# FFN attention: outputs formed already turned, probabilities divided before, and the mask and maximum moved between engines

## The chip, the cores and the metric

The kernel runs on one core of a Trainium2 chip. The metric is the device time of the execution in microseconds. Before the change it is 2437.93, the median of 3 runs (2436.02 to 2438.91). TensorE (PE) multiplies, VectorE (DVE), ScalarE (ACT) and GpSimd (POOL) work elementwise, SyncE (SP) issues most transfers of the stage looked at here.

## The reference, cut to what matters

The model is an FFN block, a 16-head attention over 1024 tokens and the same FFN block again, with layer norms and residual sums between them. The "FFN" block holds two layers of a windowed attention with a gated MLP behind it; this attention is what the change touches. For each of B = 4 batch rows, 1024 tokens, 8 heads of 64:

```python
sim = jnp.einsum('bhwid,bhwjd->bhwij', bq, bk)        # windows of 64 queries, 128 keys
mask = (i < j) | (i > j + WINDOW) | (j == -1)
sim = jnp.where(mask, -jnp.finfo(sim.dtype).max, sim)
attn = jax.nn.softmax(sim, axis=-1)
out = jnp.einsum('bhwij,bhwjd->bhwid', attn, bv)
x = x + o @ wo                                        # then norm, w1, gelu gate, w2
```

## The kernel before

`ffn_phase` runs twice (before and after the big attention). It goes through 16 tiles, 8 tiles of 128 tokens for each of 2 layers; a tile holds the same 128 tokens of all four batch rows, and most steps work on one batch row b at a time: 128 tokens as partitions, 8 heads x 128 keys = 1024 columns.

The five engines each run their own list of steps (`turn`, one in each engine's block), and `turns` calls it so that three tiles are in work at once: n is in its attention, f is in projection, norm and MLP, x is being started. A turn has four quarters. In a quarter, roughly, b of tile n goes through scores and softmax, b - 1 through transposed probabilities and outputs, and a later b is projected and rotated. The order on each engine is fixed by hand, and an instruction that waits holds up all that stands behind it on its engine. There are 14 full turns (n, f and x all present) in each phase, with a filling turn before them and an emptying one after.

The steps of one b, with their lines:

- `project_qk` (TensorE, L492), `squares` (ScalarE, L676), `rotate` (VectorE, L829 and L834), `sums` (L840), `add` and `clip` (GpSimd, L956, L962), `norms` (ScalarE, L690, L693), `normalise` (GpSimd, L968): q and k with rotary tables, normalised.
- `turn_qk` (TensorE, 8 transposes, L507), `evict_qk` (ScalarE, L701), `scores` (TensorE): first two bfloat16 matmuls put the mask into the two banks (L515), then 16 small matmuls add q times k (L522).
- `maximum` (VectorE): a reduce from PSUM gives minus the maximum per head (L845), then the same engine adds it to the scores while it moves them to `rot` in SBUF (L849). `exponentials` (ScalarE, L706), in place.
- `turn_probs` (TensorE, 8 transposes, L532), `evict_probs` (ScalarE, L711), `outputs` (TensorE, 16 matmuls, L543): the stationary operand is the transposed probabilities, the moving one is 64 columns of v and a column of ones, which gives the sums of the exponentials.
- `divide` (VectorE, L857 reciprocal, L860 multiply), `turn_outputs` (TensorE, 4 transposes, L552), `evict_outputs` (ScalarE, L717).

Once per tile come `project_out` (L559), `add_attention` (VectorE, a copy of four columns L869 and a sum L872), `centre`, `variance`, `deviation`, `scale_centred`, three times `gated` (L580, L582), `gelu` (ScalarE, L739, with a table load before and after) and `gate` (VectorE, L882), `project_down` (L589) and `add_gated` (L889, and L895 in the second layer). SP issues the transfers that copy keys and values between the windows of neighbouring tiles (`keep_keys`, `keep_values`, `mix`).

PSUM banks 2 and 3 belong to even b, 4 and 5 to odd b, and each holds in turn the transposed q and k, the scores, the transposed probabilities and the outputs of its b. `turn_qk(n, b)` therefore waits for `evict_outputs` of b - 2:

```python
pe.wait_ge(k_ready, n.cur(b))
pe.wait_ge(ot_evicted, n.cur(b) - 2)
```

## Time and profile before

| | us |
|---|---|
| median of 3 runs | 2437.93 (2436.02 to 2438.91) |
| the profiled execution | 2444.11 |
| its span, first to last instruction | 2441.1 |
| mean granted TensorE clock | 0.969 of full speed |

The two FFN phases lie at about 60 to 820 us and 1670 to 2430 us of the span, the big attention between them. A group's row gives line, engine, operation, names, count, then busy us, mean ns of one, idle time before it and what ended it. A timeline's row gives start and duration in us. A float32 matmul is recorded as two passes, so `x8` under L559 is four matmuls. Busy times in TensorE's rows overlap, since its matmuls are pipelined.

### The profile page before, as it was taken

The numbers are of one execution on the slowest core, as the hardware profiler recorded it, in microseconds if no ns is written. First come the engines' busy times: TensorE is split into PE (matmuls) and PEld (weight loads), VectorE is DVE, ScalarE is ACT, GpSimd is POOL, SyncE is SP. The second block draws the span as 40 slices with busy tenths as digits, with TensorE's granted clock in tenths as the row PEclk, the third lists the DMA queues.
The fourth block names the chain that finished last, engine by engine and source line by source line (L and its number), as shares of the span: only waits on it lengthen the run. The fifth ranks groups of instructions, "written<-read, shape, count | busy, mean of one in ns | idle before, by whom it ended". The sixth has DMA issues, their size and how long they took to land. (4 is left out here: it accounts for less than half of the span.)

```text
span 2441.1 us, 49236 instructions
## 1 busy us (share of the span) xinstructions
PE 2267.7 (93%) x17324; PEld 1078.4 (44%) x17324; DVE 1802.2 (74%) x2550; ACT 1502.4 (62%) x1989; POOL 769.5 (32%) x692
## 2 busy tenths in 40 slices
PE   3899999999998879999999999997999999999996
PEld 2455555555555312222222222223555555555553
DVE  3677677677775489989989899925767777777773
ACT  2466666666665416767767677775666666666663
POOL 2534333343442350212112113004434434433430
PEclk9999999999999869999999999998999999999998
DMA  5221111111110160211211111002111111111111
GB/s 128 50 45 41 40 40 41 42 40 41 41 42 19 47 147 5 54 30 36 51 30 39 48 30 44 14 1 47 38 45 42 39 43 41 41 40 41 41 31 35
DMA packets 156681, 104.53 MB, mean 43 GB/s; under 512 B 105255, under 2 KB 132177, under 8 KB 154257
## 3 DMA queue, kind: packets, MB, share of 16 engines
q1 hardware_dynamic: 122000, 72.32, 12.6%
q0 software_dynamic: 32656, 29.30, 5.3%
q10 hardware_dynamic: 1904, 1.31, 0.2%
q8 instruction: 74, 1.21, 0.2%
q14 instruction: 47, 0.38, 0.1%
HBM read 34.68 MB, written 8.65 MB: 18 GB/s over the span
## 5 line engine op out<-in xcount | busy, mean ns | idle before, releaser
L1474 DVE TENSOR_REDUCE att_neg_half<-psum 128x1 f32<-128x512 f32 x1024 | 655.2, 685 | 32.2 <-PE psum L1375 30.1
L1449 ACT ACTIVATE att_probs<-psum 128x1024 f32<-128x1024 f32 x512 | 496.0, 1021 | 246.0 <-PE psum L1398 244.3
L956 POOL TENSOR_TENSOR f_rot<-f_rot 128x1024 f32<-128x1024 f32 x128 | 302.2, 2361 | 556.3 <-DVE f_rot L834 556.3
L829 DVE TENSOR_TENSOR f_rot<-psum,tab 128x1024 f32<-128x1024 f32 x128 | 156.8, 1225 | 270.9 <-ACT f_sq L676 201.1
L968 POOL TENSOR_TENSOR f_rot<-f_rot,f_rnorm 128x1024 f32<-128x1024 f32 x128 | 243.6, 1903 | 283.8 <-ACT f_rnorm L693 283.8
L1398 PE MATMUL psum<-Q,K 96*128 96x512 bf16 x1024 | 272.8, 389 | 11.3 <-issue 10.7
L492 PE MATMUL psum<-wqkv,f_hT 128*128 128x512 f32 (+1 forms) x512 | 252.1, 616 | 33.0 <-DMA f_hT<-xs 16.5
L1409 PE MATMUL psum<-att_probs,att_vq 128*9 128x512 f32 x2048 | 271.9, 603 | 0.6 <-ACT att_probs L1449 0.6
L1375 PE MATMUL psum<-Km,Qm 32*128 32x512 bf16 x704 | 167.4, 409 | 15.0 <-DVE psum L1506 13.1
L706 ACT ACTIVATE f_rot<-f_rot 128x1024 f32<-128x1024 f32 x128 | 135.3, 1057 | 70.5 <-DVE f_rot L849 69.8
L834 DVE TENSOR_TENSOR f_rot<-psum,tab 128x512 f32<-128x512 f32 x256 | 163.7, 681 | 0.0
L882 DVE SCALAR_TENSOR_TENSOR f_u<-psum,b_all,f_u 114x512 f32<-114x512 f32 x96 | 71.8, 748 | 122.0 <-ACT f_u L739 122.0
L849 DVE TENSOR_TENSOR f_rot<-psum,f_neg_max 128x1024 f32<-128x1024 f32 x128 | 156.8, 1225 | 4.3
L845 DVE TENSOR_REDUCE f_neg_max<-psum 128x8 f32<-128x1024 f32 x128 | 155.5, 1215 | 0.0
L840 DVE TENSOR_REDUCE f_ss<-f_sq 128x16 f32<-128x1024 f32 x128 | 154.7, 1209 | 0.0
L492 PEld LDWEIGHTS psum<-wqkv,f_hT 128*128 128x128 f32 x512 | 94.1, 195 | 136.4 <-issue 119.0
L507 PEld LDWEIGHTS psum<-ident,f_rot 128*128 128x128 f32 x1024 | 121.4, 143 | 69.1 <-issue 65.2
L543 PE MATMUL psum<-f_v_mix,f_probsT 128*64 128x65 f32 x2048 | 146.8, 224 | 2.2 <-ACT f_probsT L711 2.2
L739 ACT ACTIVATE f_u<-psum,b_all 114x512 f32<-114x512 f32 x96 | 66.0, 688 | 131.1 <-PE psum L582 130.8
L543 PE MATMUL psum<-f_v_cur,f_probsT 128*64 128x65 f32 x2048 | 146.7, 224 | 0.0
L1375 PEld LDWEIGHTS psum<-Km,Qm 32*128 32x128 bf16 x704 | 37.5, 91 | 246.1 <-DVE att_neg_half L1474 226.1
L1398 PEld LDWEIGHTS psum<-Q,K 96*128 96x128 bf16 x1024 | 81.7, 99 | 138.1 <-issue 52.8
(149 smaller groups left out, 3723.6 us busy)
## 6 DMA issues: line engine op xcount, KB each, us to landing
f_v_mix<-f_v_cur SPq DMA_DIRECT2D x256, 130.0 KB, 2.2
f_qkT<-f_qkT SPq DMA_DIRECT2D x128, 128.0 KB, 2.3
Q<-qk_parts POOLq DMA_DIRECT2D x16, 576.0 KB, 2.3
K<-qk_parts POOLq DMA_DIRECT2D x48, 192.0 KB, 8.7
f_hT<-xs SPq DMA_DIRECT2D x128, 64.0 KB, 2.1
qk_parts<-prj_parts SPq DMA_DIRECT2D x16, 256.0 KB, 4.7
Qm<-qk_parts POOLq DMA_DIRECT2D x40, 64.0 KB, 2.2
Km<-qk_parts POOLq DMA_DIRECT2D x80, 32.0 KB, 2.4
```

The source lines that it names most:

```text
L492: last = nc.tensor.matmul(qk_pair[:, i, :], hT[:, b, :], m.wqkv[:, bass.ds(n.l, 1), i * INNER:(i + 1) * INNER].rearrange("p a n -> p (a n) ...
L543: last = nc.tensor.matmul(pair(b)[WIN * w:WIN * (w + 1), h // 4, (h % 4) * (FD + 1):(h % 4 + 1) * (FD + 1)], probsT[b % 2][:, h, WIN * w:W ...
L829: nc.vector.tensor_tensor(rot[b][:, :].rearrange("p (q h d) -> p q h d", q=2, h=FH), qk, one, ALU.mult)
L834: last = nc.vector.tensor_tensor(dst[:, :, :, 32 * i:32 * i + 32], qk[:, :, :, 32 - 32 * i:64 - 32 * i], two[:, :, :, 32 * i:32 * i + 32], ...
L849: nc.vector.tensor_tensor(rot[b][:, :].rearrange("p (j a n) -> p a j n", j=PAIRS, a=2), pair(b).rearrange("p a (j n) -> p a j n", j=PAIRS) ...
L956: nc.gpsimd.tensor_tensor(rot[b][:, :], rot[b][:, :], rot2[b % 2][:, :], ALU.add).then_inc(add_done, 1)
L968: nc.gpsimd.tensor_tensor(qk, qk, rnorm[:, b, :].unsqueeze(2).broadcast_to([P, 2 * FH, FD]), ALU.mult).then_inc(k_ready, 1)
L1375: last = nc.tensor.matmul(bank[:, :], Qm[q.slot(ahead)][rows, qt * P:(qt + 1) * P], Km[q.slot(ahead)][rows, kc * 512:(kc + 1) * 512], star ...
L1398: last = nc.tensor.matmul(e_slot(e)[:, h % 2, :], K[q.slot()][:, h, kt * P:(kt + 1) * P], Q[q.slot()][:, h, qc * 512:(qc + 1) * 512], star ...
L1409: last = nc.tensor.matmul(O[32 * h:32 * h + DH + 1, :], vq[q.slot(ahead)][:, kt, h, :], probs[u % 2][:, h, :], start=kt == 0, stop=kt == N ...
L1449: nc.scalar.activation(probs[u % 2][:, 2 * e:2 * e + 2, :], e_slot(e), ACT.Exp, scale=float(DH) ** -0.5).then_inc(e_done, 1)
L1474: last = nc.vector.tensor_reduce(neg_half[:, q.slot(ahead), row, kc:kc + 1], bank[:, :], AX.X, ALU.max, negate=True)
```

## The change

It has two parts, made together.

1. The sums of the exponentials are formed by VectorE from the probabilities (`denominators`), and GpSimd multiplies the probabilities by their reciprocals (`normalise_probs`) before they are transposed. `outputs` takes v as the stationary operand and the transposed probabilities as the moving one, so its result comes out with head dimensions as partitions. `divide` and `turn_outputs` go, and v loses its column of ones.
2. The two mask matmuls of `scores` go. VectorE adds the mask while it moves the scores from PSUM to SBUF, reduces there, and GpSimd subtracts the maximum in place (`shift`).

The lists of the engines are reordered to suit. The diff, cut:

```diff
@@ tensor
             def scores(n, b):
                 pe.wait_ge(qk_evicted, n.cur(b))
-                for h2 in range(2):
-                    nc.tensor.matmul(pair(b)[:, h2, :].rearrange("p (j n) -> p j n", j=PAIRS), m.ident_b[:, :],
-                                     m.mask[:, bass.ds(n.later, 1), :].broadcast_to([P, PAIRS, P]),
-                                     start=True, stop=False, skip_group_check=True)
...
-                                start=False, stop=True, skip_group_check=True)
+                                start=j == 0, stop=True, skip_group_check=True)
             def turn_probs(n, b):
-                pe.wait_ge(p_ready, n.cur(b))
+                pe.wait_ge(pn_ready, n.cur(b))
...
                 for h in range(FH):
+                    half = slice(FD * (h % 2), FD * (h % 2) + FD)
                     for w in range(2):
+                        o = (h // 2) * P + WIN * w
                         last = nc.tensor.matmul(
-                            pair(b)[WIN * w:WIN * (w + 1), h // 4, (h % 4) * (FD + 1):(h % 4 + 1) * (FD + 1)],
-                            probsT[b % 2][:, h, WIN * w:WIN * (w + 1)], (v_cur if w else v_mix)[b][:, h, :],
+                            pair(b)[half, 0, o:o + WIN],
+                            (v_cur if w else v_mix)[b][:, h, :], probsT[b % 2][:, h, WIN * w:WIN * (w + 1)],
                             start=True, stop=True)
                 last.then_inc(pv_ready, 1)
-            def turn_outputs(n, b):
-                pe.wait_ge(o_ready, n.cur(b))
-                for i in range(4):
-                    last = nc.tensor.transpose(pair(b)[:, 0, i * P:(i + 1) * P], o[b % 2][:, i * P:(i + 1) * P], m.ident[:, :])
-                last.then_inc(ot_ready, 1)
@@ vector
             def maximum(n, b):
                 dve.wait_ge(s_ready, n.cur(b))
-                nc.vector.tensor_reduce(neg_max[:, b, :].rearrange("p (j a) -> p a j", a=2),
-                                        pair(b).rearrange("p a (j n) -> p a j n", j=PAIRS),
-                                        AX.X, ALU.max, negate=True).then_inc(max_ready, 1)
-                dve.wait_ge(max_ready, n.cur(b))
                 nc.vector.tensor_tensor(rot[b][:, :].rearrange("p (j a n) -> p a j n", j=PAIRS, a=2),
                                         pair(b).rearrange("p a (j n) -> p a j n", j=PAIRS),
-                                        neg_max[:, b, :].rearrange("p (j a) -> p a j", a=2).unsqueeze(3).broadcast_to([P, 2, PAIRS, P]),
-                                        ALU.add).then_inc(shift_ready, 1)
-            def divide(n, b):
...
+                                        m.mask[:, bass.ds(n.later, 1), :].unsqueeze(2).broadcast_to([P, 2, PAIRS, P]),
+                                        ALU.add).then_inc(mask_done, 1)
+                dve.wait_ge(mask_done, n.cur(b))
+                dve.wait_ge(shift_ready, n.prev(b))
+                nc.vector.tensor_reduce(neg_max[:, b, :], rot[b][:, :].rearrange("p (h n) -> p h n", h=FH),
+                                        AX.X, ALU.max, negate=True).then_inc(max_ready, 1)
+            def denominators(n, b):
+                dve.wait_ge(p_ready, n.cur(b))
+                nc.vector.tensor_reduce(den[:, b, :], rot[b][:, :].rearrange("p (h n) -> p h n", h=FH),
+                                        AX.X, ALU.add).then_inc(den_ready, 1)
+                dve.wait_ge(den_ready, n.cur(b))
+                dve.wait_ge(pn_ready, n.prev(b))
+                nc.vector.reciprocal(rden[:, b, :], den[:, b, :]).then_inc(rd_ready, 1)
@@ gpsimd
+            def normalise_probs(n, b):
+                pool.wait_ge(rd_ready, n.cur(b))
+                p = rot[b][:, :].rearrange("p (h n) -> p h n", h=FH)
+                nc.gpsimd.tensor_tensor(p, p, rden[:, b, :].unsqueeze(2).broadcast_to([P, FH, P]),
+                                        ALU.mult).then_inc(pn_ready, 1)
+            def shift(n, b):
+                pool.wait_ge(max_ready, n.cur(b))
+                s = rot[b][:, :].rearrange("p (h n) -> p h n", h=FH)
+                nc.gpsimd.tensor_tensor(s, s, neg_max[:, b, :].unsqueeze(2).broadcast_to([P, FH, P]),
+                                        ALU.add).then_inc(shift_ready, 1)
```

The new order of a full turn, engine by engine and quarter by quarter:

```
TensorE  1  project_qk(n,3) turn_qk(n,1) project_out scores(n,1) turn_probs(n,0) project_v(n,3) centre outputs(n,0)
         2  project_qk(x,0) turn_qk(n,2) variance scores(n,2) turn_probs(n,1) project_v(x,0) outputs(n,1) gated(0)
         3  project_qk(x,1) turn_qk(n,3) gated(1) scores(n,3) turn_probs(n,2) gated(2) outputs(n,2)
         4  project_qk(x,2) turn_qk(x,0) project_down project_v(x,1) scores(x,0) turn_probs(n,3) project_v(x,2) outputs(n,3)
ScalarE  1  evict_outputs(f,3) squares(n,3) evict_qk(n,1) shift_tokens evict_probs(n,0) norms(n,3) values(n,3) square_centred exponentials(n,1) evict_outputs(n,0)
         2  squares(x,0) evict_qk(n,2) deviation evict_probs(n,1) values(x,0) norms(x,0) exponentials(n,2) evict_outputs(n,1) gelu(0)
         3  squares(x,1) evict_qk(n,3) gelu(1) evict_probs(n,2) gelu(2) table load, exponentials(n,3) norms(x,1) evict_outputs(n,2)
         4  squares(x,2) evict_qk(x,0) values(x,1) evict_probs(n,3) norms(x,2) values(x,2) exponentials(x,0)
VectorE  1  denominators(n,0) rotate(n,3) sums(n,3) add_attention maximum(n,1)
         2  denominators(n,1) rotate(x,0) sums(x,0) scale_centred maximum(n,2)
         3  denominators(n,2) gate(0) rotate(x,1) gate(1) sums(x,1) maximum(n,3) gate(2)
         4  denominators(n,3) rotate(x,2) sums(x,2) add_gated maximum(x,0)
GpSimd   1  normalise_probs(n,0) normalise(n,2) add(n,3) clip(n,3) shift(n,1)
         2  normalise_probs(n,1) normalise(n,3) add(x,0) clip(x,0) shift(n,2)
         3  normalise_probs(n,2) normalise(x,0) add(x,1) clip(x,1) shift(n,3)
         4  normalise_probs(n,3) normalise(x,1) add(x,2) clip(x,2) shift(x,0)
```

Before, VectorE's quarters held `divide(n,b-1)` just ahead of `maximum(n,b)`, ScalarE's `evict_outputs` stood ahead of the exponentials, and TensorE had `turn_probs` ahead of `scores` and `outputs` right behind them.

## Rows read from the trace of the kernel before

**Rows 1.** The page's busy time by engine, over the whole span.
```profile
PE 2267.7 (93%) x17324; PEld 1078.4 (44%) x17324; DVE 1802.2 (74%) x2550; ACT 1502.4 (62%) x1989; POOL 769.5 (32%) x692
```

**Rows 2.** By stretch: us, PE, PEld, DVE, ACT, POOL busy, PEclk, DMA, GB/s.
```profile
400.00:600.00 200.00, 195.27 (x1751) 116.12 (x1751) 144.04 (x176) 129.75 (x190) 79.23 (x54) 1.00 0.19 43
```

**Rows 3.** VectorE's timeline over one turn: start us, us, line, operation.
```profile
398.72 1.42 DVE L869 COPY f_x<-f_x 128x4 f32<-128x4 f32 x1
...
436.86 1.22 DVE L849 TENSOR_TENSOR f_rot<-psum,f_neg_max 128x1024 f32<-128x1024 f32 x1
...
444.06 1.42 DVE L869 COPY f_x<-f_x 128x4 f32<-128x4 f32 x1
```

**Rows 4.** Groups by line and form, 200 to 700 us, VectorE: busy us, mean ns.
```profile
L849 DVE TENSOR_TENSOR f_rot<-psum,f_neg_max 128x1024 f32<-128x1024 f32 x44 | 53.9, 1225 | 1.5
L845 DVE TENSOR_REDUCE f_neg_max<-psum 128x8 f32<-128x1024 f32 x44 | 53.4, 1215 | 0.0
...
L860 DVE TENSOR_TENSOR f_o<-psum,f_rden 128x512 f32<-128x512 f32 x44 | 30.4, 692 | 2.5
...
L857 DVE RECIPROCAL f_rden<-psum 128x8 f32<-128x8 f32 x44 | 8.9, 202 | 6.1 <-PE psum L543 6.1
```

**Rows 5.** The same view, TensorE's transposes of the divided outputs.
```profile
L552 PE MATMUL psum<-ident,f_o 128*128 128x128 f32 x176 | 28.3, 283 | 6.2 <-DVE f_o L860 5.4
```

**Rows 6.** The same view, GpSimd, and its timeline at the copy of rows 3.
```profile
L956 POOL TENSOR_TENSOR f_rot<-f_rot 128x1024 f32<-128x1024 f32 x44 | 103.9, 2362 | 195.5 <-DVE f_rot L834 195.5
L968 POOL TENSOR_TENSOR f_rot<-f_rot,f_rnorm 128x1024 f32<-128x1024 f32 x44 | 83.7, 1903 | 104.4 <-ACT f_rnorm L693 104.4
...
397.76 2.35 POOL L956 TENSOR_TENSOR f_rot<-f_rot 128x1024 f32<-128x1024 f32 x1 [5.71 <-DVE f_rot L834]
```

**Rows 7.** TensorE's timeline: filling turn, then the full turn.
```profile
87.13 0.61 PE L515 MATMUL psum<-mask,ident_b 128*128 128x512 bf16 x2 [0.73 <-ACT f_qkT L701]
...
96.20 0.60 PE L515 MATMUL psum<-mask,ident_b 128*128 128x512 bf16 x2 [0.74 <-ACT f_qkT L701]
...
399.87 0.27 PE L543 MATMUL psum<-f_v_mix,f_probsT 128*64 128x65 f32 x1
399.87 0.27 PE L543 MATMUL psum<-f_v_cur,f_probsT 128*64 128x65 f32 x1
...
426.81 1.04 PE L507 MATMUL psum<-ident,f_rot 128*128 128x128 f32 x8
...
432.52 1.10 PE L522 MATMUL psum<-f_qkT 64*64 64x128 f32 x32
...
440.17 3.60 PE L559 MATMUL psum<-f_oT,w_all 128*128 128x512 f32 x8
```

**Rows 8.** ScalarE's timeline in the same full turn.
```profile
415.50 1.28 ACT L739 ACT_TABLE_LOAD   x1
416.80 0.69 ACT L739 ACTIVATE f_u<-psum,b_all 114x512 f32<-114x512 f32 x1
417.39 1.02 ACT L676 ACTIVATE f_sq<-psum 128x1024 f32<-128x1024 f32 x1
...
425.44 0.59 ACT L717 ACTIVATE f_oT<-psum 128x512 f32<-128x512 f32 x1
...
438.12 1.06 ACT L706 ACTIVATE f_rot<-f_rot 128x1024 f32<-128x1024 f32 x1 [1.08 <-DVE f_rot L849]
```

**Rows 9.** By stretch as in rows 2; TensorE's timeline at the phase's ends.
```profile
775.00:792.00 17.00, 13.24 (x105) 7.28 (x104) 6.98 (x9) 9.61 (x11) 0.00 (x0) 1.00 0.00 1
792.00:806.50 14.50, 9.51 (x54) 4.91 (x53) 3.11 (x6) 4.16 (x5) 0.00 (x0) 0.76 0.00 0
60.00:80.00 20.00, 13.63 (x25) 5.84 (x24) 8.90 (x11) 5.45 (x9) 8.93 (x6) 0.68 0.21 47
...
66.34 3.39 PE L492 MATMUL psum<-wqkv,f_hT 128*128 128x512 f32 x4 [2.76 <-DVE f_rot L834]
...
798.04 6.20 PE L559 MATMUL psum<-f_oT,w_all 128*128 128x512 f32 x8 [0.69 <-ACT f_oT L717]
```

More of the change, by code:

```diff
@@ L393, in ffn_phase @@
         probsT = [sb(f"probsT{i}", [P, FH, P]) for i in range(2)]
-        v_cur = [sb(f"v_cur{b}", [P, FH, FD + 1]) for b in range(B)]
-        v_mix = [sb(f"v_mix{b}", [P, FH, FD + 1]) for b in range(B)]
+        v_cur = [sb(f"v_cur{b}", [P, FH, FD]) for b in range(B)]
+        v_mix = [sb(f"v_mix{b}", [P, FH, FD]) for b in range(B)]
         rden = sb("rden", [P, B, FH])
-        o = [sb(f"o{i}", [P, INNER]) for i in range(2)]
+        den = sb("den", [P, B, FH])
         oT = sb("oT", [P, 4, B, P])
@@ L601, in turn @@
                     scores(n, 1)
-                    outputs(n, 0)
+                    turn_probs(n, 0)
                     project_v(n, 3)
-                    turn_outputs(n, 0)
                 if f:
                     centre(f)
+                if n:
+                    outputs(n, 0)
                 if x:
@@ L616, in turn @@
                     scores(n, 2)
-                    outputs(n, 1)
+                    turn_probs(n, 1)
                 if x:
@@ L622, in turn @@
                 if n:
-                    turn_outputs(n, 1)
+                    outputs(n, 1)
                 if f:
@@ L637, in turn @@
                     scores(n, 3)
-                    outputs(n, 2)
+                    turn_probs(n, 2)
                 if f:
@@ L641, in turn @@
                 if n:
-                    turn_outputs(n, 2)
+                    outputs(n, 2)
                 if x:
@@ L650, in turn @@
                     project_v(x, 1)
+                    scores(x, 0)
                 if n:
@@ L653, in turn @@
                 if x:
-                    scores(x, 0)
+                    project_v(x, 2)
                 if n:
                     outputs(n, 3)
-                if x:
-                    project_v(x, 2)
-                if n:
-                    turn_outputs(n, 3)
             turns(pe, turn)
@@ L758, in turn @@
                     exponentials(n, 1)
+                    evict_outputs(n, 0)
                 if x:
@@ L779, in turn @@
                     evict_qk(n, 3)
+                if f:
+                    gelu(f, 1, n is None)
+                if n:
                     evict_probs(n, 2)
                 if f:
-                    gelu(f, 1, n is None)
                     gelu(f, 2, n is None)
-                if n:
-                    evict_outputs(n, 2)
                 if f and n:
@@ L791, in turn @@
                     norms(x, 1)
+                if n:
+                    evict_outputs(n, 2)
                 if x:
@@ L898, in turn @@
                 if n:
+                    denominators(n, 0)
                     rotate(n, 3)
@@ L903, in turn @@
                 if n:
-                    divide(n, 0)
                     maximum(n, 1)
+                if n:
+                    denominators(n, 1)
                 if x:
@@ L912, in turn @@
                 if n:
-                    divide(n, 1)
                     maximum(n, 2)
+                if n:
+                    denominators(n, 2)
                 if f:
@@ L928, in turn @@
                     gate(f, 2, n is None)
+                if n:
+                    denominators(n, 3)
                 if x:
@@ L949, in _ @@
             for b in range(B):
-                last = nc.gpsimd.memset(v_cur[b][:, :, :], 1.0)
+                last = nc.gpsimd.memset(v_cur[b][:, :, :], 0.0)
             last.then_inc(zeroed, 1)
@@ L977, in turn @@
                 if n:
+                    shift(n, 1)
+                if n:
+                    normalise_probs(n, 1)
                     normalise(n, 3)
@@ L981, in turn @@
                     clip(x, 0)
+                if n:
+                    shift(n, 2)
+                if n:
+                    normalise_probs(n, 2)
                 if x:
@@ L986, in turn @@
                     clip(x, 1)
+                if n:
+                    shift(n, 3)
+                if n:
+                    normalise_probs(n, 3)
                 if x:
@@ L991, in turn @@
                     clip(x, 2)
+                if x:
+                    shift(x, 0)
             turns(pool, turn)
```

50 lines of the change are left out of this document (19 added, 31 removed).

## The prediction

> **What bounds the kernel now.** I read the page's busy line first, for which engine is full over the whole span: TensorE 93%, VectorE 74%, ScalarE 62%, GpSimd 32% [rows 1]. The share is an average over stages, so next the table by stretch inside the first FFN: in 200 us TensorE is busy 195.27, VectorE 144.04, GpSimd 79.23, at a granted clock of 1.00 [rows 2]. TensorE is the bound of this stage. The VectorE timeline gives the beat: the four-column copy of `add_attention` comes once a turn, at 398.72 and 444.06 [rows 3], so a turn (one tile, four batch rows b) takes 45.34 us. There are 14 full turns in each of the two FFN phases, 28 in all, and a filling and an emptying turn at the ends of each. The change touches nothing outside them.
>
> Per turn TensorE works 195.27/200 x 45.34 = 44.3 us and VectorE 144.04/200 x 45.34 = 32.65 us.
>
> **TensorE's part.** Removed per b: the two mask matmuls, 0.60 us together [rows 7], and the four transposes of `turn_outputs`, 28.3 us over 44 b = 0.64 us, with their short waits for `divide` [rows 5]. That is 4 x 1.24 = 5.0 us a turn, and leaves 39.3. `outputs` keeps its 16 matmuls. Today the v_mix and v_cur matmuls start together (both at 399.87 [rows 7]), since w picks the column half. In the new form both w of a head use one half, and only neighbours of two heads differ. This costs between nothing and one more length of the step, about 1 us per b. I take nothing on the path: TensorE gets 10 us of idle time a turn (below) and stands idle right behind each `outputs`.
>
> **VectorE's part.** `maximum` was reduce 1.215 and subtract 1.225; it becomes an add (also from PSUM, 1.225) and a reduce of the same length (1.215): no difference. `divide` was reciprocal 0.202 and multiply 0.692; `denominators` is a reduce, 1.215, and a reciprocal of as many elements, 0.20 [rows 4]. So +0.52 per b, +2.1 a turn: 34.7 us of work, and 35.1 with the short waits for its own results. That alone would fit under 45.34.
>
> **The wait that comes in.** The order on VectorE is `maximum(b+1)`, then at once `denominators(b+1)`. Between the two now lie GpSimd's `shift` and ScalarE's `exponentials`, and VectorE has nothing queued to do meanwhile. Before, VectorE subtracted itself and went on with `rotate`. The shift has the form of GpSimd's row L968 (1024 elements, a broadcast second operand, in place): 1.903 us; the other GpSimd row of that length, L956, is 2.362 [rows 6]. I take the first, which has the same operands, and keep 2.36 for the range. The exponential takes 1.06 [rows 8]; handoffs are 0.04 to 0.05 (VectorE's L849 ends at 438.08 and ScalarE begins at 438.12 [rows 3, 8]), so three of them are taken as 0.14. The gap is 1.90 + 1.06 + 0.14 = 3.10 us, four times a turn: 12.4. Only in the third quarter is there something in between, `gate(f, 2)`, 0.75 us. At VectorE's own speed against GpSimd's the row says 1.903 to 1.225, a factor of 1.55.
> The Trainium skill ("GPSIMD Engine Reference", section "Engine selection") speaks against this change: it gives elementwise work on a tile to VectorE, as GpSimd is about 2 times slower with two inputs. By it the shift would be an estimated 2.45 us and the turn 2.2 us longer, some 61 us on the whole; the sum here goes by the row.
>
> ScalarE's queue adds waits, since `evict_outputs(b)` now stands behind `exponentials(b+1)`, and `squares` behind that. Third quarter: after the exponential come eviction 0.59, table load 1.28, gelu 0.69, squares 1.02 [rows 8], 3.6 us until `rotate(x, 1)` may begin, where VectorE's own work (denominators 1.42, gate 0.75) lasts 2.15: 1.45 lost. Fourth: eviction and squares, 1.6, and the two 16-element activations of `norms`, some 0.4, against 1.45: 0.6. The other two: 0.15 each. In the fourth quarter `turn_qk(x, 0)` waits for `evict_outputs(n, 2)` to free its banks, and only then come its transposes, `project_down`, `project_v` and `scores(x, 0)`. From L507's start to L522's end these now take 433.62 - 426.81 = 6.81 us with `turn_probs` and the mask between them [rows 7]; without those (0.87 and 0.60) 5.35, and they end 0.15 after VectorE wants them. Together 2.5.
>
> Turn: 35.1 + 12.4 - 0.75 + 2.5 = **49.25 us**, +3.9 against 45.34; x 28 = +109.
> Ends: a quarter of the filling turn takes 96.20 - 87.13 = 9.07 us now [rows 7]; it becomes something between that and 12.3 (a quarter of the new turn, with FFN steps that it lacks); the middle, 10.7, gives +6.5. In the emptying turn the last b's chain gains shift 1.90, denominators 1.42 and `normalise_probs` 1.90, and loses divide 0.89, turn 0.64, mask 0.60: +3.1, and about as much in its first quarters. So +12 a phase, +24.
> GpSimd itself: 3 x 1.903 + 2.362 and some 0.3 for `clip`, 8.35 us per b, and it must wait exponential + denominators (2.6) between `shift` and `normalise_probs`: 10.95 a quarter, 43.8 a turn, under 49.25. It hides there; its cover is 5 us a turn.
> SP's queue: `keep_values` and `mix` follow `outputs` and `values` as before and have over 8 us until they are needed. Nothing.
>
> **The clock.** TensorE would work 39.3 of 49.25 us. Its idle time comes in pieces: about 2.6 us before `turn_qk(n, 1)` and before `turn_qk(x, 0)` (each waits for the outputs' eviction behind an exponential), and 1.65 and 1.85 close together around `turn_qk(n, 3)`. At 97% busy the clock stayed 1.00. With 13.24 of 17 us busy it stayed too; with 9.51 of 14.5 it was 0.76, that is about half the time at the lower of the two levels (1.2 and 2.4 GHz); and in the filling of the pipeline, where TensorE stood 2.76 us before L492, it was 0.68 over 20 us [rows 9]. The new turn lies between these. A spell at the lower level doubles what it covers (the eight passes of L559: 6.20 against 3.60 [rows 7, 9]). Exposed, with almost no slack, are `gated(f, 1)`, 1.8 (two matmuls of the four in that 3.60), and the 5.35 of the fourth quarter. If a quarter of these 7.1 us doubles, the turn grows 1.7 us, +48 in all; the ends are 0 and, with both stages wholly at the lower level, 7.
>
> **Sum.** The profiled execution took 2444.1, 6.2 over the median. 2444 + 109 + 24 + 48 - 6 = **2619 us**.
>
> **Rivals.**
> 1. The same ring, but the clock stays up: 2571. For it: 80% busy is as much as in the stretch of 78% that stayed at 1.00. Against it: single waits of 2.6 us, nearer to the 2.76 one.
> 2. TensorE stays the bound and the change gains. Place: the gap between `maximum` and `denominators`. It decides for a gain when gap and ScalarE waits are under 45.34 - 35.1 = 10.2 us a turn, where I have 14.1; the shift would have to take under 1.0 us. Then a turn could fall towards 39.3 + 1, -5.0 x 28: 2298. For it are 5.0 us of removed matmul time; against it is the strict order of VectorE's queue.
> 3. More than the sum: the copy L869 takes 1.42 us in full turns, far long for four columns, and ends as GpSimd's L956 ends (400.14 and 400.11) [rows 3, 6]. GpSimd is now busy around it with two operations in a row; if the copy must sit through one more, +1.2 a turn. The Trainium skill (same page, "Specifications") has these engines share SBUF interfaces, and the trace agrees. With it, the slower shift and a longer low clock, a turn of 54 to 55: over 2690.
> 4. Part of the gaps covered by something I missed, still slower: 2460 to 2550.
>
> **Chances.** Forecast 0.52, rival 1 0.32, rival 2 0.03, rival 3 0.07, rival 4 0.06. A measurement of this kernel tells 0.2% from no change. The range takes in rival 1 with its uncertainties and ends below rival 3: 2550 to 2690. Faster 0.03, same 0.01, slower 0.96.
>
> **What would show it.** In the new profile: VectorE idle about 3 us before each `denominators` reduce, released by ScalarE's exponential; GpSimd's shift near 1.9 us; rotate waiting for squares after the gelu; the copy of `add_attention` once in 49 to 52 us; TensorE near 80% in the stage with idle ahead of L507; the granted clock under 1.00. A turn under 45 us, or VectorE waiting mainly for TensorE, would prove it wrong.

## The result and the profile after

The changed kernel takes 2679.43 us (median of 4 runs, 2678.75 to 2679.67), the kernel before 2438.09 (2436.02 to 2438.91): a ratio of 1.0991 [1.0972, 1.101], 241 us slower. The profiled execution has a span of 2677.1 us.

The page's busy line, to hold against [rows 1]:

```profile
PE 2265.8 (85%) x16556; PEld 1041.0 (39%) x16556; DVE 1881.5 (70%) x2550; ACT 1513.1 (57%) x1989; POOL 1244.9 (47%) x948
```

No engine is full: TensorE fell from 93 to 85%, VectorE from 74 to 70% though it has 79 us more to do, and GpSimd, with 475 us more, stands at 47%. The table by stretch (us, then PE, PEld, DVE, ACT and POOL busy, clock, DMA, GB/s), first for the window of [rows 2], then for the eight full turns of layer 0 and the six of layer 1 in the first FFN phase:

```profile
400.00:600.00 200.00, 165.28 (x1403) 94.72 (x1402) 131.68 (x147) 109.82 (x159) 122.99 (x75) 0.95 0.16 36
134.90:573.10 438.20, 359.62 (x2991) 202.16 (x2984) 286.61 (x314) 234.01 (x336) 262.10 (x160) 0.94 0.15 34
573.10:882.70 309.60, 263.59 (x2244) 146.65 (x2240) 209.00 (x242) 175.51 (x252) 199.28 (x121) 0.95 0.15 35
```

A turn takes 438.2/8 = 54.8 us in layer 0 and 309.6/6 = 51.6 in layer 1, 45.34 before. TensorE stands idle 30 to 36 us in 200 where it stood 5. What took its place as the bound is in the page's costliest groups (busy us, mean ns | idle just before, what ended it):

```profile
L848 DVE TENSOR_REDUCE f_den<-f_rot 128x8 f32<-128x1024 f32 x128 | 156.1, 1220 | 376.4 <-ACT f_rot L696 376.4
L966 POOL TENSOR_TENSOR f_rot<-f_rot,f_rden 128x1024 f32<-128x1024 f32 x128 | 242.7, 1896 | 342.6 <-DVE f_rden L852 342.6
L972 POOL TENSOR_TENSOR f_rot<-f_rot,f_neg_max 128x1024 f32<-128x1024 f32 x128 | 242.5, 1894 | 256.1 <-DVE f_neg_max L843 256.1
...
L508 PE MATMUL psum<-ident,f_rot 128*128 128x128 f32 x1024 | 150.9, 295 | 156.8 <-ACT f_oT L707 156.8
...
L696 ACT ACTIVATE f_rot<-f_rot 128x1024 f32<-128x1024 f32 x128 | 135.2, 1056 | 195.9 <-POOL f_rot L972 195.9
```

Three engines wait for one another in a ring: VectorE's sums of the exponentials (`denominators`, L848; "the sums" below are these) for ScalarE's exponential, that for GpSimd's shift (L972), that for VectorE's maximum (L843). VectorE loses 376.4 us there over 128 times. L508, `turn_qk`, waits 156.8 for the outputs' eviction, which stands behind an exponential in ScalarE's queue.

VectorE's timeline through the first quarters of one layer-0 turn (start us, us), to hold against [rows 3]:

```profile
403.95 1.22 DVE L848 TENSOR_REDUCE f_den<-f_rot 128x8 f32<-128x1024 f32 x1 [3.10 <-ACT f_rot L696]
...
409.34 2.34 DVE L859 COPY f_x<-f_x 128x4 f32<-128x4 f32 x1
...
413.87 1.22 DVE L843 TENSOR_REDUCE f_neg_max<-f_rot 128x8 f32<-128x1024 f32 x1
418.19 1.22 DVE L848 TENSOR_REDUCE f_den<-f_rot 128x8 f32<-128x1024 f32 x1 [3.10 <-ACT f_rot L696]
...
421.42 1.23 DVE L821 TENSOR_TENSOR f_rot<-psum,tab 128x1024 f32<-128x1024 f32 x1 [1.78 <-ACT f_sq L666]
...
431.14 1.22 DVE L848 TENSOR_REDUCE f_den<-f_rot 128x8 f32<-128x1024 f32 x1 [3.10 <-ACT f_rot L696]
...
444.66 1.22 DVE L848 TENSOR_REDUCE f_den<-f_rot 128x8 f32<-128x1024 f32 x1 [2.44 <-ACT f_rot L696]
...
451.17 0.75 DVE L879 SCALAR_TENSOR_TENSOR xs<-psum,b_all,f_x 128x512 f32 x1 [1.14 <-PE psum L584]
453.10 1.23 DVE L837 TENSOR_TENSOR f_rot<-psum,mask 128x1024 f32<-128x1024 f32 x1 [1.18 <-PE psum L520]
```

The gap between maximum and sums is 3.10, three times a turn, and 2.44 where `gate` fills 0.66 of it. In the quarter behind the copy `rotate` waits 1.78 more. The copy of four columns takes 2.34. In GpSimd's timeline the instruction beside it ends 0.04 us before it does:

```profile
409.29 2.35 POOL L948 TENSOR_TENSOR f_rot<-f_rot 128x1024 f32<-128x1024 f32 x1
...
415.17 1.90 POOL L972 TENSOR_TENSOR f_rot<-f_rot,f_neg_max 128x1024 f32<-128x1024 f32 x1 [3.31 <-DVE f_neg_max L843]
```

In layer 1, where the copy starts just before another GpSimd instruction ends, it takes 0.28:

```profile
573.11 0.28 DVE L859 COPY f_x<-f_x 128x4 f32<-128x4 f32 x1
```

And TensorE's timeline: `project_qk` at the end of the quarter before, then after the copy and in the last quarter:

```profile
401.53 1.98 PE L493 MATMUL psum<-wqkv,f_hT 128*128 x4
...
413.97 1.13 PE L560 MATMUL psum<-f_h,centre 128*128 128x512 f32 x2 [2.06 <-ACT f_h L715]
415.19 0.49 PE L544 MATMUL psum<-f_probsT,f_v_mix 128*64 128x64 f32 x4
...
417.15 2.63 PE L493 MATMUL psum<-wqkv,f_hT 128*128 x4
...
440.46 0.33 PE L544 MATMUL psum<-f_probsT,f_v_mix 128*64 128x64 f32 x4
...
445.60 1.83 PE L508 MATMUL psum<-ident,f_rot 128*128 128x128 f32 x8 [2.31 <-ACT f_oT L707]
447.23 3.72 PE L584 MATMUL psum<-f_u,w_all 114*128 114x512 f32 x6
```

Behind the idle 2.06 (`centre` waits for what follows the copy) the rows of `outputs` take 0.44 to 0.49 where they take about 0.33 elsewhere, and `project_qk` 2.63 where it takes 1.98 at 401.53. Behind the idle 2.31 the transposes take 1.83 instead of 1.06. The granted clock is 0.50 from 416 to 418 and from 446 to 449, and 1.00 in the stretches between: TensorE is at the lower of its two levels for a few microseconds twice a turn, and that is the mean clock of 0.94.

### The profile page after: what moved, and what is told of

Same layout as the page of the kernel before. It is cut to its first block and busy times, and to the rows that moved or that the text cites. A ratio compares the mean times of both kernels' runs of the same rounds, so it can differ in the third digit from the quotient of the medians.

```text
span 2677.1 us, 48298 instructions
## 1 busy us (share of the span) xinstructions
PE 2265.8 (85%) x16556; PEld 1041.0 (39%) x16556; DVE 1881.5 (70%) x2550; ACT 1513.1 (57%) x1989; POOL 1244.9 (47%) x948
## 5 line engine op out<-in xcount | busy, mean ns | idle before, releaser
L848 DVE TENSOR_REDUCE f_den<-f_rot 128x8 f32<-128x1024 f32 x128 | 156.1, 1220 | 376.4 <-ACT f_rot L696 376.4
L966 POOL TENSOR_TENSOR f_rot<-f_rot,f_rden 128x1024 f32<-128x1024 f32 x128 | 242.7, 1896 | 342.6 <-DVE f_rden L852 342.6
L972 POOL TENSOR_TENSOR f_rot<-f_rot,f_neg_max 128x1024 f32<-128x1024 f32 x128 | 242.5, 1894 | 256.1 <-DVE f_neg_max L843 256.1
L948 POOL TENSOR_TENSOR f_rot<-f_rot 128x1024 f32<-128x1024 f32 x128 | 301.8, 2358 | 48.9 <-DVE f_rot L826 48.9
L508 PE MATMUL psum<-ident,f_rot 128*128 128x128 f32 x1024 | 150.9, 295 | 156.8 <-ACT f_oT L707 156.8
L508 PEld LDWEIGHTS psum<-ident,f_rot 128*128 128x128 f32 x1024 | 121.6, 150 | 255.7 <-ACT f_oT L707 140.2
L701 ACT ACTIVATE f_probsT<-psum 128x1024 f32<-128x1024 f32 x128 | 131.0, 1023 | 149.7 <-PE psum L530 149.0
L1096 POOL DMA_DIRECT2D Qm<-qk_parts x40 | 24.1, 602 | 355.7 <-DVE att_neg_half L1492 350.8
L544 PEld LDWEIGHTS psum<-f_probsT,f_v_mix 128*64 128x64 f32 x2048 | 125.8, 144 | 125.9 <-ACT f_probsT L701 100.5
L520 PE MATMUL psum<-f_qkT 64*64 64x128 f32 x4096 | 147.2, 283 | 28.1 <-ACT f_qkT L691 28.1
L837 DVE TENSOR_TENSOR f_rot<-psum,mask 128x1024 f32<-128x1024 f32 x128 | 155.7, 1216 | 20.8 <-PE psum L520 20.0
L544 PE MATMUL psum<-f_probsT,f_v_mix 128*64 128x64 f32 x2048 | 148.4, 240 | 23.8 <-ACT f_probsT L701 21.9
L520 PEld LDWEIGHTS psum<-f_qkT 64*64 64x64 f32 x4096 | 116.3, 137 | 130.7 <-issue 130.7
```

The source lines that it names most:

```text
L508: last = nc.tensor.transpose(pair(b)[:, i // 4, (i % 4) * P:(i % 4 + 1) * P], rot[b][:, i * P:(i + 1) * P], m.ident[:, :])
L520: last = nc.tensor.matmul(pair(b)[WIN * w:WIN * (w + 1), h2, j * P:(j + 1) * P], qkT[b][half, 0, j, WIN * (w + 1):WIN * (w + 2)], qkT[b][h ...
L544: last = nc.tensor.matmul(pair(b)[half, 0, o:o + WIN], (v_cur if w else v_mix)[b][:, h, :], probsT[b % 2][:, h, WIN * w:WIN * (w + 1)], st ...
L948: nc.gpsimd.tensor_tensor(rot[b][:, :], rot[b][:, :], rot2[b % 2][:, :], ALU.add).then_inc(add_done, 1)
L966: nc.gpsimd.tensor_tensor(p, p, rden[:, b, :].unsqueeze(2).broadcast_to([P, FH, P]), ALU.mult).then_inc(pn_ready, 1)
L972: nc.gpsimd.tensor_tensor(s, s, neg_max[:, b, :].unsqueeze(2).broadcast_to([P, FH, P]), ALU.add).then_inc(shift_ready, 1)
```

## The experiments

**Theories.** Ring: VectorE waits for shift and exponential with nothing queued in between; 3.1 us four times a turn and the waits on ScalarE behind it. Rivals, with the letters of the expectations: the outputs' part costs and not the mask's, since the eviction of the outputs stands behind the exponential and starves TensorE (B); GpSimd's load is the limit (C). The ring theory is A. The copy and the low clock are terms of their own beside the ring. Every ratio is against the kernel before on the same chip, whose median there lay between 2438 and 2444.

| run | median us | ratio [95%] | mean turn of the first phase, layer 0 / 1 |
|---|---|---|---|
| the change | 2679.4 | 1.099 [1.097, 1.101] | 54.8 / 51.6 |
| p1_only | 2487.2 | 1.018 [1.015, 1.022] | 47.7 / 46.2 |
| p2_only | 2662.5 | 1.090 [1.087, 1.093] | 51.3 / 52.5 |
| shift_dve | 2570.8 | 1.053 [1.050, 1.056] | 50.5 / 48.3 |
| copy_early | 2631.8 | 1.078 [1.074, 1.082] | 51.1 / 51.5 |
| filler | 2656.5 | 1.089 [1.085, 1.092] | 51.9 / 52.4 |
| reorder | 2733.3 | 1.121 [1.117, 1.124] | 55.4 / 53.7 |
| reorder_p1 | 2734.3 | 1.121 [1.118, 1.125] | 54.5 / 54.7 |
| den_late | 3165.2 | 1.297 [1.292, 1.302] | 68.2 |
| ahead | 2769.2 | 1.134 [1.130, 1.137] | 54.9 / 55.6 |
| ahead_p1 | 2782.4 | 1.140 [1.137, 1.143] | 58.0 / 55.7 |
| ahead2 | 2585.1 | 1.058 [1.056, 1.061] | 49.4 / 49.4 |
| ahead2_p1 | 2563.4 | 1.050 [1.047, 1.053] | 49.1 / 49.2 |

**Each part alone.** `p1_only` keeps the new sums, normalising and outputs, and puts mask and maximum back:

```diff
 scores:   +two mask matmuls (ident_b x mask) ahead of the 16 small ones
 maximum:  reduce from PSUM, then subtract on VectorE; exponentials wait for that
-shift     (GpSimd, all four calls)
```

> The first part of the change alone (denominators by VectorE, probabilities divided by GpSimd, outputs formed turned); mask and maximum as in the kernel before: two mask matmuls, reduce, then VectorE subtracts while it evicts. Orders as in the changed kernel. Ring theory (VectorE's queue waits at denominators for shift and exponential): the gap ahead of the denominators falls from 3.10 us to exponential 1.06 + 0.1 = 1.2 us, 4 x 1.9 = 7.6 us a turn less, so a turn of about 47 us at most (54.8 in layer 0 now) and a total of 2455 (2420 to 2490). Rival B (the loss is TensorE starved by the outputs' eviction standing behind the exponential, whoever subtracts the maximum): still over 2600. Rival C (GpSimd's own work is the limit): it falls by 1.9 us per b as well, 2430 to 2480, so this run tells A and C from B only.

`p2_only` is the kernel before with `scores` and `maximum` of the change and `shift` on GpSimd; `divide` and `turn_outputs` stay:

```diff
-two mask matmuls
 maximum:  add mask, reduce
+pool: shift(n,1) shift(n,2) shift(n,3) shift(x,0) behind each clip
```

> The second part alone, put into the kernel before with its orders: mask added by VectorE, maximum subtracted by GpSimd; divide and turn_outputs stay. Ring theory: VectorE has no denominators to wait at, but squares stand behind the exponential on ScalarE and rotate behind squares on VectorE, so VectorE waits shift 1.9 + exponential 1.06 + squares 1.02 = 4.1 us after each maximum where it waits 2.3 to 3.2 now; TensorE is relieved of 2.4 us a turn. Turn 46 to 50 us, total 2460 to 2570. Rival B (the outputs part is what costs): not slower than before, 2380 to 2440. Rival C (GpSimd's work is the limit): 6.45 us per b is far from a limit, so also about 2380 to 2440.

The first came out in its range, at 2487, where B wanted over 2600; rival C had 2430 to 2480, so this run hardly speaks against C. The second is far above its own range: 2662. Groups of VectorE from 200 to 550 us, `p2_only`:

```profile
L827 DVE TENSOR_TENSOR f_rot<-psum,tab 128x1024 f32<-128x1024 f32 x28 | 34.3, 1225 | 90.6 <-PE psum L530 62.5 <-ACT f_sq L674 28.1
...
L880 DVE SCALAR_TENSOR_TENSOR f_u<-psum,b_all,f_u 114x512 f32<-114x512 f32 x21 | 15.7, 747 | 38.0 <-ACT f_u L737 38.0
```

the same two groups in the kernel before, 200 to 550 us:

```profile
L829 DVE TENSOR_TENSOR f_rot<-psum,tab 128x1024 f32<-128x1024 f32 x31 | 38.0, 1225 | 63.6 <-ACT f_sq L676 44.0 <-PE psum L532 19.5
...
L882 DVE SCALAR_TENSOR_TENSOR f_u<-psum,b_all,f_u 114x512 f32<-114x512 f32 x22 | 16.5, 748 | 24.1 <-ACT f_u L739 24.1
```

and the ScalarE timeline of `p2_only` at one of those waits:

```profile
301.78 1.06 ACT L704 ACTIVATE f_rot<-f_rot 128x1024 f32<-128x1024 f32 x1 [2.02 <-POOL f_rot L972]
302.74 1.00 ACT L674 ACTIVATE f_sq<-psum 128x1024 f32<-128x1024 f32 x1
```

Here no sums follow the maximum; `rotate` does. It waits for `turn_probs` (62.5 of the 90.6) and for `squares` (28.1), and both stand behind the exponential, which waits for GpSimd. VectorE loses (90.6 + 38.0)/350 x 51.3 = 19 us a turn, against (63.6 + 24.1)/350 x 45.34 = 11 before: the kernel before had this ring already, without the shift in it. The gap closes through ScalarE's queue even where VectorE's own order is not strict. My expectation had that queue, with 4.1 us of wait after each maximum, and still came out too low: the waits of one turn are 4.48, 5.17, 3.84 and 4.48, the turn is 51.3 and not 46 to 50, and the phase's first copy comes 13 us later than before (139.9 against 126.8). So the second part alone makes nearly the whole loss, and B falls. The parts do not add: +44 and +219 against +241. The rows show where they overlap: in the changed kernel the wait behind the maximum is 3.10 before the sums and about 0.4 before `rotate`, so the sums' own 1.4 us lie inside what `p2_only` waits (4.48).

**The engine of the shift.** `shift_dve` is the changed kernel with the subtraction on VectorE:

```diff
 maximum:
+    dve.wait_ge(max_ready, n.cur(b))
+    nc.vector.tensor_tensor(s, s, neg_max..., ALU.add).then_inc(shift_ready, 1)
-pool: shift
```

> The changed kernel with one thing different: VectorE subtracts the maximum in place (SBUF to SBUF) right behind its reduce, instead of GpSimd. Ring theory: the gap goes from 3.10 to 1.2 us, but VectorE works 1.22 us more per b: 0.7 x 4 = 2.8 us a turn less and somewhat less low clock: 2595 (2560 to 2625). Rival C (GpSimd the limit): 7.6 us a turn less, about 2470. Rival B (evictions behind exponentials starve TensorE): the exponential comes 0.7 earlier per b, the same as the ring theory, so B is not told apart here.

It gives VectorE 4.9 us a turn more and GpSimd 7.6 less, and is 109 us faster. Groups, 200 to 550 us:

```profile
L847 DVE TENSOR_TENSOR f_rot<-f_rot,f_neg_max 128x1024 f32<-128x1024 f32 x28 | 34.3, 1225 | 1.0
...
L852 DVE TENSOR_REDUCE f_den<-f_rot 128x8 f32<-128x1024 f32 x28 | 34.2, 1220 | 27.3 <-ACT f_rot L696 27.3
```

The same operation takes 1225 ns here and 1894 on GpSimd, a factor of 1.55, and the wait before the sums falls from 3.1 to about 1.1 (27.3 us over 28 times, with a shorter one in the third quarter). The Trainium skill ("GPSIMD Engine Reference", section "Engine selection") would have it on VectorE; the trace agrees in the direction, with 1.55 where the page says about 2. GpSimd's load as the limit (rival C) would have given 2470: out. It was the 1.9 us inside the ring that cost, more than the engine's work.

**The copy.** `copy_early` issues the four-column copy at the head of VectorE's turn, into the gap:

```diff
 turn:
+    last_column(f)
     denominators(n, 0) rotate(n, 3) sums(n, 3)
-    add_attention(f)      # with the copy
+    add_attention(f)      # without it
```

> The changed kernel with add_attention's four-column copy moved to the head of VectorE's turn, ahead of the wait of denominators(n, 0), where GpSimd is in shift and then idle. In layer 0 the copy takes 2.34 us on VectorE's path, as long as GpSimd's add at that time; in layer 1 it takes 0.28. If the copy waits for GpSimd's instruction and this is on the path, layer 0's turns drop from 54.8 to about 51.6 (2.1 for the copy and the low clock that comes with the late centre), layer 1's stay within 0.3: total 2679 - 16 x 3.2 = 2628 (2610 to 2650). If the layers differ for another reason, or the copy's time is hidden, 2670 to 2680.

Met: 2631.8. VectorE's timeline, `copy_early`:

```profile
279.87 0.16 DVE L858 COPY f_x<-f_x 128x4 f32<-128x4 f32 x1
283.06 1.22 DVE L848 TENSOR_REDUCE f_den<-f_rot 128x8 f32<-128x1024 f32 x1 [3.02 <-ACT f_rot L696]
```

Where GpSimd is idle the copy takes 0.16. Layer-0 turns fall by 3.7: 2.18 of the copy, and about 1.4 of the wait for squares (421.42 above), since `centre` comes in time and `project_qk` runs at full clock. Layer 1, where the copy took 0.28, hardly changes (51.5 against 51.6).

**The clock.** `filler` adds five matmuls a turn whose result nothing reads, where TensorE would be idle:

```diff
 turn_qk:  +1 matmul (centre x wqkv, 512 columns) for b=3, +2 for b=0, ahead of the wait
 turn:     +2 of them ahead of centre(f)
```

> The changed kernel plus five float32 matmuls a turn whose results nobody reads, placed where TensorE stands idle: two ahead of centre, one ahead of turn_qk(n, 3), two ahead of turn_qk(x, 0). Clock theory: the granted clock was 0.94 in the full turns, with the half level just behind the idle pieces of 2.1 and 2.3 us; with these filled it stays near 1.00 and a turn loses the 1.2 us that project_qk takes longer in the second quarter and the 2 us that transposes and project_down take longer in the fourth: 28 x 2.5 to 3.3, total 2590 to 2615. If the low clock is hidden under the ring (the rival), the total stays at 2675 to 2685, or rises by what the extra matmuls delay (at most 0.3 us each).

TensorE's timeline, `filler` (L506 are the added ones; two matmuls, four records):

```profile
293.73 1.88 PE L506 MATMUL psum<-wqkv,centre 128*128 128x512 f32 x4
...
298.29 1.98 PE L493 MATMUL psum<-wqkv,f_hT 128*128 x4
...
326.31 1.06 PE L516 MATMUL psum<-ident,f_rot 128*128 128x128 f32 x8 [0.69 <-ACT f_oT L719]
327.21 2.74 PE L592 MATMUL psum<-f_u,w_all 114*128 114x512 f32 x6
```

By stretch (us, busy times, clock, DMA, GB/s), `filler`:

```profile
200.00:550.00 350.00, 312.31 (x2584) 171.31 (x2577) 240.65 (x266) 197.08 (x282) 221.90 (x137) 1.00 0.15 35
```

With more to do TensorE keeps 1.00 in this stretch and `project_qk` is back at 1.98, the transposes at 1.06 and `project_down` at 2.74; the turn of layer 0 falls by 2.9 us as expected, with the 3.10 gaps unchanged. Layer 1 loses instead (52.4 against 51.6), so the whole is 23 us and not the 65 to 90 expected. The update of X, in the kernel of the change and in `filler`:

```profile
612.21 0.69 DVE L885 SCALAR_TENSOR_TENSOR X<-xs,X  x1 [0.21 <-DVE xs L879]
...
695.96 1.92 DVE L897 SCALAR_TENSOR_TENSOR X<-xs,X  x1 [0.21 <-DVE xs L891]
```

The clock gives VectorE back the 1.13 that `add_gated` waited there, but the update now begins earlier beside GpSimd's `add` and takes 1.92 instead of 0.69. And the two matmuls ahead of `centre` fill no idle time in layer 1, where the copy is short: they hold up `outputs` and the projection, and `rotate` waits 1.36 for squares instead of 0.15. Held turn against turn (from 573.11 in the changed kernel, from 656.63 in `filler`), -1.13, +1.23 and +1.21 make the 1.3 us by which this one is longer, 51.9 against 50.6. No run took the two apart.

**Other orders.** If the gap is the cost, work for VectorE between maximum and sums should take it away. `reorder` does that with `project_qk` behind `turn_probs` (the copy early, the other lists to suit):

```diff
 VectorE 1: -denominators(n,0) rotate(n,3) sums(n,3) add_attention maximum(n,1) | denominators(n,1)
            +rotate(n,3) sums(n,3) denominators(n,0) add_attention maximum(n,1) | rotate(x,0) sums(x,0) denominators(n,1)
 TensorE 1: -project_qk(n,3) turn_qk(n,1) ... turn_probs(n,0)
            +turn_qk(n,1) ... turn_probs(n,0) project_v(n,3) project_qk(x,0)
```

> The changed kernel's arithmetic with other orders: project_qk and squares of the next b come ahead of the exponential, so that rotate and sums lie between maximum and denominators on VectorE; add and clip come ahead of normalise_probs on GpSimd; outputs and their eviction come ahead of centre and of the exponential; the copy at the head of VectorE's turn. Ring theory: rotate and sums (3.5 us) cover shift and exponential (3.1), VectorE needs about 36 us a turn, TensorE 39.3 and GpSimd 33.4, so a turn of 41 to 46 us, clock near 1.00: total 2390 (2330 to 2470). If the operations themselves and not their order were the cost (GpSimd as the limit, contention of GpSimd with VectorE), it stays above 2550.

> The same orders with the mask on TensorE and the maximum subtracted by VectorE as before (first part of the change only). TensorE needs 41.7 us a turn, VectorE 35. Ring theory: turn of 43 to 46, total 2400 (2360 to 2460), against 2487 for the first part in its own order.

Both failed: 2733 and 2734. VectorE's groups, 200 to 550 us, `reorder`:

```profile
L832 DVE TENSOR_TENSOR f_rot<-psum,tab 128x1024 f32<-128x1024 f32 x26 | 31.8, 1222 | 91.1 <-ACT f_sq L670 91.1
L859 DVE TENSOR_REDUCE f_den<-f_rot 128x8 f32<-128x1024 f32 x26 | 31.4, 1208 | 0.0
```

The sums wait for nothing any more, and `rotate` waits 3.5 us each time: with the projection behind the transposes of the probabilities, the sums wait behind `rotate`, it for the squares, these for the projection, and that stands behind `turn_probs`, which waits for `normalise_probs` of the sums before (up to 2.67 us in one turn). A wider ring, closed by my order of TensorE.

`den_late` moves only VectorE's `denominators` behind `rotate` and `sums`, with the other lists as in the change:

```diff
 VectorE 2: -denominators(n,1) rotate(x,0) sums(x,0)
            +rotate(x,0) sums(x,0) denominators(n,1)     (and so in 1, 3, 4)
```

> The changed kernel with VectorE's list alone reordered: denominators(b) behind rotate and sums of the next b. Ring theory: it can't cover the gap, because squares, which rotate needs, stand behind the exponential on ScalarE; VectorE then waits shift 1.9 + exponential 1.06 + eviction 0.59 + squares 1.02 + handoffs = 4.7 us four times a turn (19) where the gap and the waits for squares were 14.9: about +4 a turn, total 2740 to 2820. If VectorE's own order is all that matters, it drops by up to 12 us a turn.

3165 us, slower as expected but by far more: its `rotate` waits 7.50 for squares and a `gate` 8.86, and the mean clock of the whole falls to 0.886. The denominators, and with them the transposes of the probabilities and `outputs`, come later by a whole `rotate` and its squares; TensorE's next projection stands behind that `outputs`, and the next squares behind the projection. That this is the loop follows from the lists; no run took it apart.

`ahead` therefore runs projection, squares and rotate one b further ahead on TensorE and ScalarE too:

```diff
 TensorE 1: -project_qk(n,3) ...  2: project_qk(x,0) ...  3: project_qk(x,1)  4: project_qk(x,2)
            +project_qk(x,0) ...  2: project_qk(x,1) ...  3: project_qk(x,2)  4: project_qk(x,3)
 ScalarE  : squares one b later likewise; VectorE as in reorder
```

> The changed kernel's arithmetic; project_qk, squares and rotate run one b further ahead: TensorE projects b + 1 more at the head of each quarter, in its idle time, so squares are done before the exponential, and rotate and sums lie between maximum and denominators on VectorE. GpSimd adds and clips ahead of normalise_probs; the copy is at the head of VectorE's turn; keep_values(n, 3) moves behind the staging of the next rows. It differs from the failed reorder in that project_qk stands ahead of turn_probs, not behind it, so denominators, normalise_probs and turn_probs are no longer in the way of the next rotate. Ring theory: VectorE waits for squares under 1 us a quarter, quarters of about 11.5, 10.5, 12 to 13 and 11.5, a turn of 45 to 47, total 2440 to 2500. If rotate still waits 3 us or more for squares, or denominators for the exponential, the total stays over 2600 and the ring is wider than I say.

> The same orders with the mask on TensorE and the maximum subtracted by VectorE as before (first part only). TensorE needs 41.7 us a turn, VectorE about 36, GpSimd 26. Expected a turn of 43.5 to 45.5, total 2390 to 2450, so equal to or a little under the kernel before; 2487 was the first part in the changed kernel's order. If over 2480, the order doesn't matter to the first part.

Failed again, at 2769 and 2782. TensorE's timeline, `ahead`:

```profile
308.34 3.59 PE L493 MATMUL psum<-wqkv,f_hT 128*128 x4 [5.09 <-DMA f_hT<-xs]
311.76 1.04 PE L508 MATMUL psum<-ident,f_rot 128*128 128x128 f32 x8
```

The projection now stands at the head of the turn and needs the load of the next tile, which has not landed: 5.09 us idle, then half speed (3.59 against 1.98), and VectorE waits 8.74 us for `project_out`. The gap before the sums was gone.

`ahead2` has the same VectorE list with that projection behind the scores and ScalarE's squares to suit:

```diff
 TensorE 1: -project_qk(x,0) turn_qk(n,1) project_out scores(n,1) turn_probs(n,0)
            +turn_qk(n,1) project_out scores(n,1) project_qk(x,0) turn_probs(n,0)
```

> As the run ahead, whose VectorE went from maximum to rotate, sums and denominators without a wait but whose first quarter lost 8.7 us (project_qk(x, 0) stood first on TensorE and waited for its rows, staged behind a late transfer on SP's queue) and whose fourth lost 3 us (turn_qk(x, 0) behind project_qk(x, 3)). Here project_qk(x, 0) comes behind scores(n, 1), project_qk(x, 1) behind scores(n, 2) and project_qk(x, 3) behind scores(x, 0), squares likewise. Ring theory: quarters of about 11.5, 10, 12.4 and 11, a turn of 44 to 47 us, total 2410 to 2490, near the kernel before although all operations of the changed kernel are there. If GpSimd's operations cost by themselves (as a limit or by contention), it stays above 2550.

> The same orders with the mask on TensorE and the maximum subtracted by VectorE (first part only). Turn of 43 to 46, total 2380 to 2450: the shorter chain of the two, but 2.4 us more TensorE work a turn. If the order chosen for the changed kernel was not what cost the first part its 2%, it stays at 2480 or above.

2585 and 2563: both missed their ranges, but `ahead2` is 94 us under the changed kernel with the shift still on GpSimd. It also has the copy at the head of VectorE's turn, which alone gave 48 (`copy_early`), so 47 us are left for the order. VectorE's timeline, `ahead2`:

```profile
303.97 1.21 DVE L843 TENSOR_REDUCE f_ss<-f_sq 128x16 f32<-128x1024 f32 x1
305.10 1.21 DVE L859 TENSOR_REDUCE f_den<-f_rot 128x8 f32<-128x1024 f32 x1
...
324.95 0.75 DVE L892 SCALAR_TENSOR_TENSOR xs<-psum,b_all,f_x 128x512 f32 x1 [4.69 <-PE psum L584]
```

TensorE's timeline, `ahead2`, just before:

```profile
318.08 1.97 PE L508 MATMUL psum<-ident,f_rot 128*128 128x128 f32 x8 [3.09 <-ACT f_oT L711]
319.85 4.88 PE L584 MATMUL psum<-f_u,w_all 114*128 114x512 f32 x6
```

No sums wait, but other waits of VectorE have come in their place: per turn about 4.2 us at the gates, 3.9 at `add_gated`, 2.8 at `rotate` and 2.4 at `scale_centred`. The one at `add_gated` is the last quarter: `turn_qk(x, 0)` waits 3.09 for the outputs' eviction behind the exponential, TensorE then runs at half speed (4.88 against 2.74 for these six), and VectorE waits 4.69. By the mark in its expectation, a time above 2550 speaks for GpSimd's operations costing by themselves. Against that stands that the first part in the same orders (`ahead2_p1`), with 240 us less of GpSimd's work, is only 22 us faster. It is also slower than in its own order (2487): covering the gap before the sums did not bring its 2% back, though the new order brings waits of its own, so that what costs the 2% is not shown. No version with either part beats the kernel before.

## Why the prediction was right or wrong

**The direction and the ring: right.** The bound passes from TensorE to waits, VectorE stands idle 3.10 us before each sums, released by ScalarE; forecast 3.10, made of 1.90 (measured 1.894), 1.06 (1.056) and handoffs. `shift_dve`, which shortens that and gives VectorE 1.2 us more work for it, gave back 109 us; `ahead2`, which covers it, gave back 47 beyond the copy, since other waits came in. The row for the shift's engine was the right one: 1.894 against the 2.362 kept for the range. GpSimd itself is not the limit: it has 2.7 us idle before each `normalise_probs`, as forecast (2.6).

**The waits on ScalarE's queue: right in size in the third quarter, not in the fourth.** Third quarter 1.10 + 0.18 + 0.26 = 1.5 (forecast 1.45); the 1.10 is `gate(f, 0)` waiting for the gelu behind the table load, where I had `rotate` waiting for squares. In the fourth 0.37 + 1.14 + 1.18 = 2.7 against 0.75 (0.6 and 0.15); most of that is the lower clock (1.83 and 3.72 for 1.06 and 2.74), and `filler` took 1.5 of it away.

**The turn: under-sized.** The two phases' 28 full turns average 53.4 us (747.8/14), +8.1 against 45.34; I had 3.9 and 1.7 for the clock, 5.6. Two terms miss, both in layer 0, where a turn is 54.8:
- The copy: 2.34 us and not 1.42, because it starts just as GpSimd's L948 does and waits for all of it. This is my third rival, held at 0.07 and priced at 1.2; it costs 0.92 directly, and through `centre` it opens the idle 2.06 that brings the clock down. `copy_early` gave back 3.7 a turn.
- The clock: I took a quarter of the 7.1 exposed us, 1.7. Two spells a turn cost 1.4 (second quarter, where `rotate` waits 1.78, and 0.41 in `filler`) and 1.5 (fourth), and `filler` gave back 2.9. I had left out that a spell also reaches `outputs` and `project_qk`, whose squares VectorE waits for. I had the places half right: of the two idle pieces of 2.6 us, the one before `turn_qk(x, 0)` came (2.31), the one before `turn_qk(n, 1)` did not (0.96), and the other fall of the clock came behind `centre`, by way of the copy. And the row that I gave for "doubles" (6.20 against 3.60) is a factor of 1.7.

The other 1.7 us of a layer-0 turn (54.8 less 49.25, 0.92 and 2.9) are waits of 0.2 to 0.4 that I did not count. In layer 1 the turn is 51.6, near the 49.25 + 1.7, but only because the copy takes 0.28 there and not the 1.42 in my sum, which makes up for waits that I had left out.

**The ends: over-sized.** I had +24. The first copy comes at 134.9 us, 126.8 before, so 8 at the head of the first phase. Between the two traces, whose spans differ by 236.0, the full turns make +113.0 in the first phase and +111.0 in the second, and all ends 12. So the whole is 224 + 12, where I had 157 + 24; the 241 between the medians is 5 more, as the trace before was 6 us over its median.

**How much of it is luck.** The ring was forecast with its place, its parts and its size, and it came. The total is 60 us above the forecast, and the range ends only 11 above the result: I had drawn its end between my sum and rival 3, whose mechanism (the copy sits through a whole GpSimd instruction, a turn of 54 to 55) I held at 0.07 and which came in layer 0. That layer 1 has the copy at 0.28, and that the ends were over-sized, kept the time inside.

**The rivals.** The clock did not stay up (rival 1). TensorE did not stay the bound (2). No gap was covered by something else (4). `p1_only` shows why no gain could come: even without the shift a turn is 47.7, and VectorE still waits 1.1 to 2.5 before the sums, four times (6.6 in one turn). The removed matmul time (5.0 a turn, of which `p1_only` has 2.6) bought only idle time of TensorE. `outputs` with v stationary takes 1.2 us per b (400.26 to 401.46), against 1.15 before (399.87 to 401.02): the low end of my bounds.

**What stays open.** Why the first part alone costs 2%, and more in the order of `ahead2`; whether an order exists in which the outputs' eviction need not stand behind the exponential. That last one was not tried.

## What to carry to other kernels

Before moving an operation between two engines, walk the queues from the operation's producer to its next consumer: if the producer's engine itself needs the result next, the whole trip is idle time for it, whatever the busy shares say; and look at what stands behind the waiting instruction on the engine in the middle, as it can close the same gap when the first one is open. Taking work off the bounding engine is worth something only as long as the others can feed it, and an idle piece of 2 us on TensorE can cost more than itself, as here, where what followed two of them ran slow. Two changes that lengthen one ring don't add up; time each alone.
